# Mid-patch transpose of the input, half-tiles for late experts and resident output biases in a ViT block with LSTM and mixture of experts

## What was changed

Three things. The order of the patch stage: TensorE transposes the normalized token n+2 between the float32 and the half-precision part of the projection of token n+3, where it did so after both, and SyncE asks for expert piece n+2 in slot n, where it asked for piece n. The tiles: the first 32 stay as they are; later ones are made of two halves of 128 rows, each with an expert and a first row of its own, which makes 41 of them where there were 48 (73 tiles in all, 80 before). Up matmuls, GELUs, row loads, bias additions and destination computations of a late tile are then done half by half. The biases: `b2` of all experts is loaded once (1 MB in SBUF, over the buffers of the patch split) after the last patch, and VectorE reads the expert's number into a register and picks the row; before, each tile had its own broadcast DMA of 64 KB.

```diff
+UNITS = (2 * TOKENS - ROWS * EARLY - E) // P + E
+PAIRS = -(-UNITS // HALVES)
+TILES_B = EARLY + PAIRS
+ENTRIES = EARLY + HALVES * PAIRS
...
+        b2s = sb("b2s", [P, E, HID])
+        xparts = b2s[:, :, :].rearrange("p e h -> p (e h)").bitcast(F16).rearrange("p (q c b) -> p q c b", q=4, c=KS)
+        xhi = [xparts[:, i] for i in range(2)]
+        xlo = [xparts[:, 2 + i] for i in range(2)]
...
+        def entry(j, a=0):
+
+            return j if j < EARLY else EARLY + HALVES * (j - EARLY) + a
+
+        def rows_in(eng, j):
+
+            eng.wait_ge(xt_in[j % 4], 16 * sum(1 if i < EARLY else HALVES for i in range(j % 4, j + 1, 4)))
...
-                if 0 <= n <= PIECES - 1:
-                    if n >= 4:
-                        through(sp, ex_lo_done, n - 4)
-                    sp.dma_start(ex_raw[:, n % 4, :], we[:, bass.ds(n * PIECE, PIECE)]
-                                 ).then_inc(ex_in[n % 4], 16)
+                piece = n + 2
+                if 0 <= piece <= PIECES - 1:
+                    if piece >= 4:
+                        through(sp, ex_lo_done, piece - 4)
+                    sp.dma_start(ex_raw[:, piece % 4, :], we[:, bass.ds(piece * PIECE, PIECE)]
+                                 ).then_inc(ex_in[piece % 4], 16)
...
-                    row = sp.value_load(tabi[0:1, 1, bass.ds(j, 1)], min_val=0, max_val=E * CAP)
-                    sp.dma_start(xt[j % 4], rows_of(sent, row)).then_inc(xt_in[j % 4], 16)
-                j = n + 1
-                if 0 <= j <= TILES_B - 1:
...
-                    e = sp.value_load(tabi[0:1, 0, bass.ds(j, 1)], min_val=0, max_val=E - 1)
-                    sp.dma_start(b2r[:, j % 4, :],
-                                 b2[bass.ds(e, 1), :].rearrange("a h -> (a h)").partition_broadcast(P)
-                                 ).then_inc(b2_in[j % 4], 16)
+                    for a in range(1 if j < EARLY else HALVES):
+                        row = sp.value_load(tabi[0:1, 1, entry(j, a):entry(j, a) + 1], min_val=0, max_val=E * CAP)
+                        if j < EARLY:
+                            sp.dma_start(xt[j % 4], rows_of(sent, row)).then_inc(xt_in[j % 4], 16)
+                        else:
+                            sp.dma_start(xt[j % 4][:, a, :], sent[bass.ds(row, P), :]).then_inc(xt_in[j % 4], 16)
+                if n == -1:
+                    sp.wait_ge(tok_done, (T - 1))
+                    sp.wait_ge(lo_done, (T - 1))
+                    sp.dma_start(b2s[:, :, :].rearrange("p e h -> p (e h)"),
+                                 b2.rearrange("e h -> (e h)").partition_broadcast(P)).then_inc(b2_in, 16)
...
-            def gelu(n, half, e):
+            def gelu(n, half, experts):
...
                 for i in range(2):
-                    cols = slice(i * ROWS, (i + 1) * ROWS)
-                    last = act.activation(up[:, cols], up[:, cols], ACT.Gelu,
-                                          bias=b1s[:, bass.ds(e * FC + 2 * half + i, 1)], scale=1.0 / E_SCALE)
+                    for a, e in enumerate(experts):
+                        cols = slice(i * ROWS + a * width, i * ROWS + (a + 1) * width)
+                        last = act.activation(up[:, cols], up[:, cols], ACT.Gelu,
+                                              bias=b1s[:, bass.ds(e * FC + 2 * half + i, 1)], scale=1.0 / E_SCALE)
...
-                    dve.scalar_tensor_tensor(yo[j % NO], ps_down(j).rearrange("p (a h) -> p a h", a=HALVES),
-                                             1.0 / E_SCALE,
-                                             b2r[:, j % 4, :].unsqueeze(1).to_broadcast([P, HALVES, HID]), ALU.mult,
-                                             ALU.add).then_inc(y_done, 1)
+                    down = ps_down(j).rearrange("p (a h) -> p a h", a=HALVES)
+                    for a in range(1 if j < EARLY else HALVES):
+                        e = dve.value_load(tabi[0:1, 0, entry(j, a):entry(j, a) + 1], min_val=0, max_val=E - 1)
+                        if j < EARLY:
+                            ins = dve.scalar_tensor_tensor(yo[j % NO], down, 1.0 / E_SCALE,
+                                                           b2s[:, bass.ds(e, 1), :].to_broadcast([P, HALVES, HID]),
+                                                           ALU.mult, ALU.add)
+                        else:
+                            ins = dve.scalar_tensor_tensor(yo[j % NO][:, a, :], down[:, a, :], 1.0 / E_SCALE,
+                                                           b2s[:, bass.ds(e, 1), :].rearrange("p a h -> p (a h)"),
+                                                           ALU.mult, ALU.add)
+                    ins.then_inc(y_done, 1)
...
+                    for a in range(1 if n < EARLY else HALVES):
+                        here = slice(0, HALVES) if n < EARLY else slice(a, a + 1)
+                        ins = dve.scalar_tensor_tensor(dsti[n % NO][:, here], xt[n % 4][:, here, HID + 1],
+                                                       tabj[:, 0, entry(n, a):entry(n, a) + 1],
+                                                       xt[n % 4][:, here, HID], ALU.not_equal, ALU.add)
+                    ins.then_inc(dst_done, 1)
...
+                    if n >= 0:
+                        transpose_x()
                     pe.wait_ge(lo_done, t)
                     project(t, 0, KS).then_inc(tok_done, 1)
-                t = n + 2
-                if 0 <= t <= T - 1:
...
-                    through(pe, xn_done, t)
-                    if t >= 4:
-                        through(pe, yT_done, t - 4)
-                    pe.transpose(ps_T[:, 0:P], xn[:, t % 2, :], ident).then_inc(xT_ps, 1)
+                if n < 0 or t > T - 1:
+                    transpose_x()
...
-                            for k, (w_, r) in enumerate(((ex_hi, x_hi), (ex_hi, x_lo), (ex_lo, x_hi))):
-                                w1 = w_[:, bass.ds(e, 1), 0, c * P:(c + 1) * P].rearrange("p a f -> p (a f)")
-                                last = pe.matmul(ps_up(n, half)[:, i * ROWS:(i + 1) * ROWS], w1, r,
-                                                 start=(k == 0), stop=(k == 2))
+                            for a, e in enumerate(experts):
+                                cols = slice(a * width, (a + 1) * width)
+                                for k, (w_, r) in enumerate(((ex_hi, x_hi), (ex_hi, x_lo), (ex_lo, x_hi))):
+                                    w1 = w_[:, bass.ds(e, 1), 0, c * P:(c + 1) * P].rearrange("p a f -> p (a f)")
+                                    last = pe.matmul(ps_up(n, half)[:, i * ROWS + a * width:i * ROWS + (a + 1) * width],
+                                                     w1, r[:, cols], start=(k == 0), stop=(k == 2))
```

More of the change, by code:

```diff
@@ L39 @@
 CAP = TOKENS + ROWS
-TILES_B = (2 * TOKENS - E) // ROWS + E
 ROW = HID + 2
@@ L65 @@
 C_ID, C_TRI, C_ONE, C_IOTA, C_EBASE, C_TOK, C_BSC, C_POW, C_J = np.cumsum([0, P, P, P, UG * E, E, T, 4, 1]).tolist()
-C_END = C_J + 1
+C_END = C_J + 2
 def constants():
@@ L80, in constants @@
     c[:, C_J] = ROWS * np.arange(P)
+    c[:, C_J + 1] = P * np.arange(P)
     return c
@@ L105, in tower @@
         xraw = [patches[:, i] for i in range(NX)]
-        xhi = [sb(f"xhi{i}", [P, KS, P], F16) for i in range(2)]
-        xlo = [sb(f"xlo{i}", [P, KS, P], F16) for i in range(2)]
+        b2s = sb("b2s", [P, E, HID])
+        xparts = b2s[:, :, :].rearrange("p e h -> p (e h)").bitcast(F16).rearrange("p (q c b) -> p q c b", q=4, c=KS)
+        xhi = [xparts[:, i] for i in range(2)]
+        xlo = [xparts[:, 2 + i] for i in range(2)]
         ws = sb("ws", [P, KC + 1 - KS, HID])
@@ L171, in tower @@
         tab1 = sb("tab1", [P, 3])
-        tabj = sb("tabj", [P, 2, TILES_B])
+        tabj = sb("tabj", [P, 2, ENTRIES])
         warm = sb("warm", [P, 1])
-        diagonals = sb("diagonals", [P, 2, TILES_B])
-        tabi = sb("tabi", [1, 2, TILES_B], I32)
+        diagonals = sb("diagonals", [P, 2, HALVES * PAIRS])
+        tabi = sb("tabi", [1, 2, ENTRIES], I32)
         padi = sb("padi", [1, E], I32)
-        pad = sb("pad", [P, HALVES, ROW])
+        pad = sb("pad", [P, ROW])
         arena = patches[:, :, :, :].rearrange("p q c b -> p (q c b)")
@@ L192, in tower @@
         hlo = [part(FC * ROWS // 2).bitcast(F16) for _ in range(4)]
-        b2r = part(4 * HID).rearrange("p (a h) -> p a h", a=4)
         bk = [patches[:, i, 0:2 * CT, :] for i in range(NX)]
@@ L268, in tower @@
         xt_in = [sem(f"xt_in{i}") for i in range(4)]
-        b2_in = [sem(f"b2_in{i}") for i in range(4)]
+        b2_in = sem("b2_in")
         in_ps, in_hi, in_done = sem("in_ps"), sem("in_hi"), sem("in_done")
@@ L417, in step @@
                         sp.dma_start(dst, src).then_inc(const_in, 16)
-                if 0 <= n <= PIECES - 1:
-                    if n >= 4:
-                        through(sp, ex_lo_done, n - 4)
-                    sp.dma_start(ex_raw[:, n % 4, :], we[:, bass.ds(n * PIECE, PIECE)]
```

(82 more changed lines are left out.)

## What the kernel has to compute

```python
# patch embedding of 128 images, 65 tokens (class token + 8x8 patches of 28x28x3), 128 wide
tokens = einsum('bpi,hi->bph', patches, W) + b              # IN_D = 2352
h = concatenate([cls, tokens], 1) * pos_embed
# LSTM over the 65 tokens on the layer norm of h
h = h + lstm(layernorm(h))                                  # gates = x W_ih^T + h W_hh^T + biases
# mixture of 16 experts, the best 2 of each token
xt = layernorm(h).reshape(-1, 128)                          # 8320 rows
gates = probabilities of the top 2 of softmax(xt @ router_w.T + router_b)
for e in range(16):
    acc += (gelu(xt @ w1[e].T + b1[e]) @ w2[e].T + b2[e]) * gates[:, e]     # D_FF = 512
out = h + acc
```

## Where the time went without the edit

| what | value |
|---|---|
| time, median of 3 | 727.69 us (724.0 to 727.83) |
| the profiled execution's own time, and its span | 727.39 us, 725.6 us |
| TensorE (PE) busy | 626.2 us, 86% |
| VectorE (DVE) busy | 576.4 us, 79% |
| ScalarE (ACT) busy | 486.6 us, 67% |
| GpSimd (POOL) busy | 416.4 us, 57% |
| granted TensorE clock, mean | 0.963 |

### Its profile

One profiled execution on the slowest core, in us unless ns is written; L12 is line 12 of the kernel. 1 busy time (PEld: TensorE's weight loads), 2 busy tenths in 40 slices (PEclk: granted clock), 3 DMA queues, 4 the chain that ended last, 5 costly groups with the idle time before them and its releaser, 6 DMA issues. The chain is left out here.

```text
span 725.6 us, 25112 instructions
## 1 busy us (share of the span) xinstructions
PE 626.2 (86%) x7952; PEld 588.6 (81%) x7952; DVE 576.4 (79%) x1839; ACT 486.6 (67%) x1335; POOL 416.4 (57%) x446
## 2 busy tenths in 40 slices
PE   3999999999999999899888878899899999999500
PEld 2999989899999999899888856788789899999400
DVE  4577888787887878877988878987778888888577
ACT  4366766665766656666665576677778888888555
POOL 0122224766776767768557777777766766666600
PEclk9899999999999999999999999999999999999855
DMA  8777776778777777778765223355453333333098
GB/s 316 278 237 247 239 250 217 246 237 269 247 265 246 248 240 259 244 246 265 242 219 185 76 65 102 106 139 155 145 132 113 102 103 108 103 117 88 13 364 337
DMA packets 72189, 141.72 MB, mean 195 GB/s; under 512 B 13111, under 2 KB 55683, under 8 KB 63871
## 3 DMA queue, kind: packets, MB, share of 16 engines
q1 hardware_dynamic: 62416, 121.69, 52.3%
q0 software_dynamic: 9280, 17.21, 6.6%
q10 hardware_dynamic: 366, 1.21, 0.5%
HBM read 116.35 MB, written 25.66 MB: 196 GB/s over the span
## 5 line engine op out<-in xcount | busy, mean ns | idle before, releaser
L1076 POOL DMA_INDIRECT back<-patches x160 | 156.5, 978 | 68.1 <-issue 56.6
L1098 PE MATMUL bank<-ws,patches 128*128 128x128 f32 (+1 forms) x1408 | 175.9, 282 | 12.7 <-DMA patches<-in_x 12.7
L1054 POOL DMA_INDIRECT sent<-pay,slot_own x130 | 160.8, 1237 | 40.2 <-issue 39.0
L1098 PEld LDWEIGHTS bank<-ws,patches 128*128 128x128 f32 (+1 forms) x1408 | 166.7, 196 | 12.8 <-issue 9.5
L577 ACT ACTIVATE bank<-bank,b1s 128x256 f32<-128x256 f32 x320 | 130.8, 454 | 43.5 <-PE bank L1247 41.9
L947 DVE TENSOR_TENSOR patches<-bank,patches 128x512 f16<-128x512 f32 x160 | 109.5, 685 | 31.0 <-ACT patches L586 24.4
L1264 PE MATMUL bank<-ex_hi,patches 128*128 x1280 | 111.5, 219 | 5.1 <-DVE patches L963 4.4
L1247 PE MATMUL bank<-patches,ex_hi 128*128 128x256 f16 x640 | 111.0, 275 | 5.5 <-DVE patches L947 3.0
L1030 POOL TENSOR_TENSOR ex_lo<-ex_raw,ex_hi 128x256 f16<-128x256 f32 x64 | 43.8, 684 | 107.1 <-ACT ex_raw L566 106.9
L586 ACT ACTIVATE patches<-bank 128x512 f16<-128x512 f32 x160 | 97.8, 612 | 0.0
L1264 PEld LDWEIGHTS bank<-ex_hi,patches 128*128 128x128 f16 x1280 | 86.4, 98 | 10.3 <-issue 7.8
(11 more groups left out here) (139 smaller groups left out, 1436.0 us busy)
## 6 DMA issues: line engine op xcount, KB each, us to landing
patches<-in_x SPq DMA_DIRECT2D x64, 1152.0 KB
patches<-sent SPq DMA_DIRECT2D x80, 130.0 KB
patches<-back SPq DMA_DIRECT2D x13, 640.0 KB, 6.5
ex_raw<-in_we SPq DMA_DIRECT2D x64, 128.0 KB
patches<-in_b SPq DMA_DIRECT2D x80, 64.0 KB
posr<-in_pos SPq DMA_DIRECT2D x65, 64.0 KB
out_tower<-h SPq DMA_DIRECT2D x13, 320.0 KB, 5.3
back<-patches POOLq DMA_INDIRECT x160
```

The lines of the kernel that those rows point to most:

```text
L1054: pool.indirect_dma_start(sent, bass.IndirectOffsetOnAxis(ap=slot_own[:, g % 4, k, col:col + 1], axis=0), pay[:, t % NP, :], None, bounds_ ...
L1076: pool.indirect_dma_start(back, bass.IndirectOffsetOnAxis(ap=dsti[j % NO][:, k:k + 1], axis=0), yo[j % NO][:, k, :], None, bounds_check=2 ...
L1098: last = pe.matmul(bank_of, l, w_, start=(c == KS and k == 0), stop=(c == KS - 1 and k == 2))
```

## A guess before measuring

The prediction took TensorE as nearly full in the patch stage and ScalarE as pacing late expert tiles. Its sum was 727.7 - 15 (patch stage) - 8 (fewer late tiles) + 1 (VectorE's register loads) = 706 us, range 693 to 720.

## Measured

Run time went up by 13.8%.

| what | before | after |
|---|---|---|
| time, median of 10 runs each | 727.76 us | 827.89 us (824.91 to 830.18) |
| ratio of after to before, 95% interval | | 1.138 (1.135 to 1.141) |
| profiled execution, its span | 727.39 us, 725.6 us | 828.07 us, 826.0 us |
| PE, DVE, ACT, POOL busy | 626.2, 576.4, 486.6, 416.4 us | 696.2, 591.6, 496.5, 404.3 us |
| granted TensorE clock, mean | 0.963 | 0.965 |

The change costs 100 us. The 40 slices of the page, now of 20.6 us each, show where: from slice 28 to 37, the late tiles, VectorE's and ScalarE's digits are 5 and 6, where they were 7 and 8 in the late tiles before, and TensorE's are 8 instead of 9.

The account below looks back on a forecast made before the run.

Parts of the forecast that it names:

- TensorE stays under ScalarE's pace in a late tile: Expert stage, late tiles: TensorE needs less than ScalarE's 3.16 us per tile, since 128-column matmuls come every 57 ns.
- ScalarE sets the pace of late tiles: Expert stage: eight 128-column GELUs add 0.62 us to ScalarE's 2.54, making 3.16 us per late tile, 3.22 with register loads.
- the 8 us that were forecast: Expert stage: gain from fewer late tiles, 41 x 3.22 = 132 us against 48 x 2.91 = 140.
- VectorE's register loads may cost early tiles 1 us in all: Expert stage, early tiles: VectorE's new register loads may add 1 us; the removed bias loads ended no wait seen.
- The way to slower that was named: VectorE's loads and split operations stretch late tiles to 3.8 us, earlier transpose eats patch gain: about 744 us; slower 0.09.
- 10 to 20 of the 19.8 us that TensorE stands in the patch stage: Patch stage, 100 to 400 us: earlier pieces and transpose cut TensorE's 19.8 us wait for xT_lo at L1133, likeliest by 15.

## Review

### Why the prediction was wrong

The forecast was 706 us, faster; the kernel took 827.89 us, 13.8% slower.

The main cause, shown by adding and by removing it: TensorE's own register instructions. Weights that are picked by an expert's number need an address register, set anew for each chunk and each of the two precision parts. Half-tiles of two experts double these settings, and the down matmuls got a second register in the early tiles too, although both halves belong to one expert there. Eight address instructions more in a tile's down matmuls, with a second register to set up, put into the kernel before with nothing else changed, made it 795.48 us instead of 728.11 and its late tiles 3.96 us instead of 2.95. Taken out of TensorE's tiles again (both halves of a late tile with the first half's expert, its up matmuls reordered to share each weight, the other engines as changed), they left 713.9 us. In the changed kernel the 32 early tiles cost 20.4 us more than before, and the late ones, though seven fewer, 76.3 us more.

Point by point:

- That TensorE stays under ScalarE's pace in a late tile, because 128-column matmuls come every 57 ns. This is the step that failed. The interval was read where setting the addresses is hidden; the cost of setting more of them was left out. Before, with 256 columns, three up matmuls took 0.33 us (two groups began at 610.31 and 610.64 us), and a pair of settings was hidden behind them. In the changed kernel three up matmuls of 128 columns with a new pair come every 0.24 us, where 3 x 57 ns is 0.17; these are starts of two such groups in a late tile:

```profile
698.12 0.28 PE L1287 MATMUL bank<-patches,ex_hi 128*128 128x128 f16 x2
...
698.36 0.28 PE L1287 MATMUL bank<-patches,ex_hi 128*128 128x128 f16 x2
```

With 16 pairs instead of 8 and two register loads instead of one, a late tile went to 5.4 us, not 3.22. In one such tile the up and down matmuls together were 1.6 us longer than before, and the stretch ahead of them, where the register loads stand, 0.8 us; no run tests that split.

- That ScalarE sets the pace of late tiles, at 3.16 us, or 3.22 with register loads. Near as a bound, and beside the point: in the changed kernel ScalarE waited for TensorE. With TensorE's register work taken out, the late tile took 3.18 us and ScalarE was busy 98% of the time, though TensorE was too, so that ScalarE's pace is not shown. The late tiles then took 127.1 us instead of 138.8: fewer tiles would have paid, by more than the 8 us that were forecast, had the addresses been free.

- That VectorE's register loads may cost early tiles 1 us in all. No such cost shows: with one address for both halves of early tiles, and the loads still there, the early tiles took 3.45 us against 3.51 before. In the changed kernel they lost 20 us, but on TensorE.

- The way to slower that was named, VectorE's register loads stretching late tiles to 3.8 us, had the wrong engine. With VectorE freed of loads and split bias additions the kernel took 822.6 us, against 827.89. The waits of the changed kernel say as much: VectorE waited 61.8 us for TensorE's transposes in the expert stage.

- That 10 to 20 of the 19.8 us that TensorE stands in the patch stage would be won, likeliest 15. This gain, from the earlier expert pieces and the earlier transpose, was mis-sized: with this part alone the kernel took 724.76 us against 729.22, 4.5 us, and TensorE's wait fell from 19.8 to 15.1 us. ScalarE's waits for the pieces' DMAs did end, and in a slot that routes tokens its gates were on time, but xT_lo, which TensorE waits for, stayed behind VectorE's routing operations. These got longer: two kinds of subtraction among them, 0.29 us each before, took 0.63 and 0.81 us in the mean from 100 to 400 us of the changed kernel. That this is why the rest of the wait stayed is read from one slot and not tested.

The Trainium skill's page "Perfetto Trace Analysis", section "Sequencer Loop", says that a sequencer reads one instruction after the other, pushes engine instructions into a queue and carries out control instructions itself. The traces agree: the address instructions are rows of TensorE's sequencer, at 46 and 32 ns each, and a pair with its three matmuls of 128 columns takes 0.24 us where three matmuls at 57 ns are 0.17. That makes the count of register instructions per tile a thing to compare before a forecast.

### What to carry to other kernels

Before giving matmuls addresses that are read at run time, count the address settings per tile and compare them with the matmuls that hide them; in these traces three matmuls of 256 columns with a pair of settings came at 0.33 us, no more than the matmuls take, and three of 128 at 0.24, 0.07 us more. Share one register wherever two operands are known to have the same index, and order loops so that all matmuls of one address follow each other. Where the profile shows an engine idle for "issue" and every other engine waiting for it, ask for its sequencer's own instructions before blaming the engines on the chain.

### What the runs showed of the hardware that was not expected

The step from hidden to paying was steep. In the kernel before with a second address, eight more address instructions (48 and 32 ns in the median) and a longer set-up (38 ns where it was 29) cost a late tile 1.0 us (2.95 to 3.96), three times the 0.33 us that these durations add up to. In one such tile the down matmuls took 2.00 us (645.24 to 647.24) where they took 1.34 before, and 0.69 us passed from the transposes to the first up matmul (643.23 to 643.92) where it was 0.32. The tile's register load, 302 ns in the median in both kernels, stands ahead of the up matmuls and may no longer be hidden there; no run isolates it.

Loads of a register by TensorE's sequencer (TENSOR_LOAD) took 308 ns in the median and 296 at least (114 of them). The Trainium skill's page "DMA: Bandwidth & Descriptors", section "Latency and other measured facts", gives about 600 ns as the floor of a `tensor_load`, without saying what the figure includes; here the measurement decides, and the recorded durations are half of that.

One of VectorE's routing subtractions, which reads two tiles in SBUF, went from 0.29 to 0.80 us in the median; in one slot of the changed kernel, at 148.52 us, it fell on GpSimd's work, and the indirect DMA issue that overlapped it took 1.72 us, where the median is 1.04. The Trainium skill's page "SBUF — State Buffer", section "SBUF: two separate sides", says that VectorE and GpSimd share one pair of ports, and that an operation of VectorE with two inputs in SBUF and one of GpSimd that reads SBUF block each other for a whole instruction. That both durations rose agrees with it, and no run here isolates it.
